# Layer 2's plain-sum products: one f32 matmul replaced by three 16-bit matmuls

### What is the reference?

```python
def _L1_gnn_ref(x, adj_a, adj_b, W_sa, a_sa, W_gcnb, b_gcnb, Wa, ba, Wb, bb):
    type_sum_a = adj_a @ x
    type_sum_b = adj_b @ x
    attn_a = sigmoid(concat([type_sum_a, x]) @ Wa.T + ba)
    attn_b = sigmoid(concat([type_sum_b, x]) @ Wb.T + bb)
    h = x @ W_sa
    scores = (h @ a_sa[0, :Hd])[:, None] + (h @ a_sa[0, Hd:])[None, :]
    e = where(adj_a != 0, exp(-leaky_relu(scores, 0.01)), 0.0)
    x_a = (e / (sum(e, axis=1, keepdims=True) + 1e-05)) @ h
    x_b = adj_b @ (x @ W_gcnb) + b_gcnb
    return sigmoid(attn_a * x_a + attn_b * x_b)
x = layernorm(x + _L1_gnn_ref(x, adj, adj, ...))
```

### What was edited?

Z is no longer copied out as f32. ACT takes its high 16-bit part, scaled, and a new DVE operation (`take_low1`) subtracts that from PSUM and writes the low part; the next chunk's plain sums wait for the latter. The weights get high, low and scaled high parts (`w1_parts`), made in the first chunk by `gate_weights` on DVE at steps 1, 5 and 6, with a maximum over partitions on POOL and the high part on ACT at step 5. The parts live where ACT's degree sums had their scratch output; that output goes to `wg`, after DVE has read it for the parts. Each pair of L862 matmuls becomes six 16-bit ones. Scales move into columns, and the row sum's rounding is now two operations. Left out of the diff are the allocation of `s1col`, the new semaphores, and a wait of the load of `b1row` that changes its semaphore; the rest is whole. `weight_scale`, of which the diff shows a part, is a chain of short DVE operations, each waiting for the one before it.

```diff
--- before.py
+++ after.py
@@ -169,6 +169,8 @@
         banks = (prod, small)
         z16 = zt[:, :, :].bitcast(F16).rearrange("p s (k n) -> p s k n", k=2)
         w0_parts = [tile.bitcast(F16).rearrange("p (k d) -> p k d", k=2) for tile in (biasg[:, :], t[:, 1, :], w02[:, 0, 0:D])]
+        w1_parts = spill[:, 0:6 * (D + 3)].bitcast(F16).rearrange("p (j k d) -> p j k d", j=3, k=2)
+        wg_bytes = wg[:, :, :].rearrange("p k d -> p (k d)").bitcast(F8)[:, 0:NP // 2]
         w2_parts = zone[:, 2 * NB * P:2 * NB * P + 6 * (D + 1)].bitcast(F16).rearrange("p (j k d) -> p j k d", j=3, k=2)
         junk = [t[:, 0, i * P:(i + 1) * P].bitcast(BF16) for i in range(2)]
@@ -411,6 +414,8 @@
             g.memset(adj_t[:, :, N:NP], 0.0).then_inc(adj_padded, 1)
             pool.wait_ge(adj_padded, 1)
             shifted_deviation(HALVES - 1, 0, cshift[:, :])
+            pool.wait_ge(s1_made, 1)
+            g.partition_all_reduce(s1col[:, 1:2], s1col[:, 0:1], P, bass.bass_isa.ReduceOp.max).then_inc(s_pool, 1)
 
             n = [0]
@@ -423,7 +428,7 @@
             def degree_roots(p):
 
                 two = slice(2 * p, 2 * p + 2)
-                pool.wait_ge(rows_summed, p + 1)
+                pool.wait_ge(rows_summed, 2 * p + 2)
                 column(g.tensor_scalar(r3[:, two], rowsum[:, two], 1.0, None, ALU.add))
                 column(g.tensor_scalar(r3b[:, two], r3[:, two], 1e-30, None, ALU.max))
                 column(g.tensor_tensor(out=r3x[:, two], in0=r3b[:, two], in1=mhalf[:, 0:2], op=ALU.pow))
@@ -583,11 +588,12 @@
 
                 m, part = divmod(k, 2)
                 if k == 0:
+                    act.wait_ge(w1_rest, 2)
                     act.wait_ge(adj_padded, 1)
                     act.wait_ge(unpacked, len(BITS) * (HALVES - DIRECT))
                 wait(act, deg_part, k)
-                a.activation(spill[:, :], adj_t[:, m, part * (NP // 2):(part + 1) * (NP // 2)],
-                             ACT.Copy, scale=1.0 / EDGE, accum_out=degp[:, part * NB + m:part * NB + m + 1]).then_inc(deg_part, 1)
+                a.activation(wg_bytes, adj_t[:, m, part * (NP // 2):(part + 1) * (NP // 2)],
+                             ACT.Copy, scale=1.0 / EDGE, saturate=False, accum_out=degp[:, part * NB + m:part * NB + m + 1]).then_inc(deg_part, 1)
 
             def tanh_gates(unit):
@@ -613,7 +619,7 @@
                 width = widths(c)
                 act.wait_ge(z_done, Q * (c + 1))
                 act.wait_ge(prod_done, NB + 4 * c)
-                a.activation(zt[:, :, 0:width], PZ[:, :, 0:width], ACT.Copy).then_inc(zt_ready, 1)
+                a.activation(z16[:, 0, :, 0:width], PZ[:, :, 0:width], ACT.Copy, scale=ZS).then_inc(zt_ready, 1)
 
             def take_ut(c):
@@ -665,6 +671,10 @@
                             middle_block(q)
                         if q == 1:
                             cap(GROUPS[1], GROUPS[2])
+                        if q == 5:
+                            act.wait_ge(s1_made, 7)
+                            a.activation(w1_parts[:, 0, :, 0:D + 2], wg[:, :, 0:D + 2], ACT.Copy,
+                                         scale=s1col[:, 3:4]).then_inc(w1_high, 1)
                         if q == 8:
                             last_blocks()
                     if c > 0 and q == (2 if c == 1 else 1):
@@ -850,16 +860,18 @@
             def attention_products(unit):
 
                 c, place = divmod(unit, 2)
-                pe.wait_ge(zt_ready, ZT1 + c + 1)
+                pe.wait_ge(z_low, c + 1)
                 pe.wait_ge(ut_ready, c + 1)
                 wait(pe, mixed, 2 * unit)
                 if unit == 0:
                     pe.wait_ge(y_done, NB)
-                    pe.wait_ge(w1_centered, 4)
+                    pe.wait_ge(w1_rest, 3)
                 for b in range(2):
                     at = (2 * place + b) * P
                     for k in range(2):
-                        mm(quad[:, 2 * b, 0:D + 3], zt[:, k, at:at + P], wg[:, k, :], start=(k == 0), stop=(k == 1))
+                        for i, (part, wpart) in enumerate(((0, 0), (0, 1), (1, 2))):
+                            mm(quad[:, 2 * b, 0:D + 3], z16[:, part, k, at:at + P], w1_parts[:, wpart, k, :],
+                               start=(k == 0 and i == 0), stop=(k == 1 and i == 2))
                     for k in range(2):
                         ins = mm(quad[:, 2 * b + 1, 0:D + 1], ut[:, k, at:at + P], wsa[:, k, :], start=(k == 0), stop=(k == 1))
                     ins.then_inc(prod_done, 1)
@@ -872,7 +884,7 @@
                 if q == 0 and c == 0:
                     pe.wait_ge(zlo_ready, HALVES - 1)
                 if q == 0 and c > 0:
-                    pe.wait_ge(zt_ready, ZT1 + c)
+                    pe.wait_ge(z_low, c)
                 for mi in range(2):
                     for f in range(2):
                         for part in range(2):
@@ -970,7 +982,7 @@
 
             def layer2(c, cp, width):
                 if first(c):
-                    pe.wait_ge(zt_ready, ZT2)
+                    pe.wait_ge(z_low, CH)
                     spots = {0: lambda: attention_products(HALVES - 1), 4: weight_sums}
                 else:
                     p = 2 * c - 2
@@ -1119,6 +1131,30 @@
                 link(v.tensor_scalar(col[:, 3:4], col[:, 3:4], 2.0 ** 14, None, ALU.mult))
                 link(v.tensor_scalar(col[:, 4:5], col[:, 3:4], factor, None, ALU.mult))
                 link(v.tensor_scalar(col[:, 5:6], col[:, 2:3], 2.0 ** -14 / factor, None, ALU.mult))
+                if signal is s1_made:
+                    link(v.tensor_scalar(col[:, 6:7], col[:, 3:4], ZS, None, ALU.mult))
+                    link(v.tensor_scalar(col[:, 7:8], col[:, 5:6], 0.5, None, ALU.mult))
+
+            def gate_weights(n):
+                if n == 1:
+                    v.tensor_reduce(s1col[:, 0:1], wg[:, :, 0:D + 2], AX.XY, ALU.max, apply_absolute_value=True).then_inc(s1_made, 1)
+                    v.memset(w1_parts[:, 0, :, D + 2:D + 3], 0.5).then_inc(w1_rest, 1)
+                    v.memset(w1_parts[:, 1, :, D + 2:D + 3], 0.0)
+                if n == 5:
+                    weight_scale(s1col, s1_made, 2, XS * ZS)
+                if n == 6:
+                    dve.wait_ge(w1_high, 1)
+                    v.scalar_tensor_tensor(out=w1_parts[:, 1, :, 0:D + 2], in0=wg[:, :, 0:D + 2], scalar=s1col[:, 3:4],
+                                           in1=w1_parts[:, 0, :, 0:D + 2], op0=ALU.mult, op1=ALU.subtract).then_inc(w1_rest, 1)
+                    dve.wait_ge(w1_rest, 1)
+                    v.tensor_scalar(w1_parts[:, 2, :, :], w1_parts[:, 0, :, :], ZS, None, ALU.mult).then_inc(w1_rest, 1)
+
+            def take_low1(c):
+
+                width = widths(c)
+                dve.wait_ge(zt_ready, ZT1 + c + 1)
+                v.scalar_tensor_tensor(out=z16[:, 1, :, 0:width], in0=z16[:, 0, :, 0:width], scalar=-1.0 / ZS,
+                                       in1=PZ[:, :, 0:width], op0=ALU.mult, op1=ALU.add).then_inc(z_low, 1)
 
             def first_weights_max():
                 dve.wait_ge(w0_loaded, 16 * 3)
@@ -1335,7 +1371,7 @@
                 dve.wait_ge(wx_loaded, 32)
                 center_rows(link)
                 dve.wait_ge(w2_loaded, 64)
-                v.tensor_scalar(biasg[:, :], biasg[:, :], XS, None, ALU.mult).then_inc(prep_read, 1)
+                v.tensor_scalar(biasg[:, :], biasg[:, :], s1col[:, 4:5], None, ALU.mult).then_inc(prep_read, 1)
                 dve.wait_ge(prep_read, 1)
 
             def mask(g):
@@ -1382,26 +1418,30 @@
                                 ALU.add).then_inc(cols_made, 1)
                 dve.wait_ge(cols_made, 4 + 3 * unit + 1)
                 dve.wait_ge(prod_done, NB + 2 * unit + 2)
-                v.scalar_tensor_tensor(out=gate[:, two, :], in0=quad[:, 0::2, D:D + 2], scalar=1.0 / XS, in1=xab[:, two, :],
+                v.scalar_tensor_tensor(out=gate[:, two, :], in0=quad[:, 0::2, D:D + 2], scalar=s1col[:, 5:6], in1=xab[:, two, :],
                                        op0=ALU.mult, op1=ALU.add).then_inc(gate_pre, 1)
                 v.tensor_tensor(den[:, two], quad[:, 1::2, D:D + 1].rearrange("p b o -> p (b o)"), ccol[:, 2 * unit:2 * unit + 2],
                                 ALU.add).then_inc(cols_made, 1)
                 for b in range(2):
                     v.tensor_tensor(t1[:, unit % 2 * 2 + b, :], quad[:, 2 * b, 0:D], biasg[:, :], ALU.add).then_inc(biased, 1)
                 v.tensor_scalar(rowsum[:, 2 * unit:2 * unit + 2], quad[:, 0::2, D + 2:D + 3].rearrange("p b o -> p (b o)"),
-                                MAGIC, MAGIC, ALU.add, ALU.subtract).then_inc(rows_summed, 1)
+                                2.0 / (D * XS * SHIFT * ZS), MAGIC, ALU.mult, ALU.add).then_inc(rows_summed, 1)
                 dve.wait_ge(cols_made, 4 + 3 * unit + 2)
                 v.reciprocal(den[:, two], den[:, two]).then_inc(cols_made, 1)
+                dve.wait_ge(rows_summed, 2 * unit + 1)
```

(18 more changed lines are left out.)

### What did one profiled run look like?

How to read it: one execution, slowest core, us unless ns; L and a number is a source line. 1 busy time by engine, 2 the same in 40 slices (tenths; PEclk the granted TensorE clock), 3 DMA queues, 4 the chain that set the end, 5 groups by cost and what they waited for, 6 DMA issues and landing times. The chain is left out here.

```text
span 901.2 us, 13791 instructions
## 1 busy us (share of the span) xinstructions
PE 862.2 (96%) x5208; PEld 530.7 (59%) x5208; DVE 594.1 (66%) x1591; ACT 451.0 (50%) x604; POOL 121.1 (13%) x249
## 2 busy tenths in 40 slices
PE   1989999999999999999999999999999999999995
PEld 1869888985445455545544554686455555675453
DVE  5677878779884767766677778576544443561557
ACT  2657556656896958868778779553100000000000
POOL 1001101102000130132022112122100000010112
PEclk9999999999999999999999999999999999999998
DMA  9999676411010010100000000000000000000012
GB/s 318 315 278 427 244 259 250 112 14 30 13 12 1 1 13 1 12 1 1 12 1 1 7 1 0 4 2 1 1 1 1 1 1 1 1 1 1 24 48 81
DMA packets 23692, 56.11 MB, mean 62 GB/s; under 512 B 8270, under 2 KB 17100, under 8 KB 21068
## 3 DMA queue, kind: packets, MB, share of 16 engines
q1 hardware_dynamic: 23626, 55.24, 19.2%
HBM read 51.81 MB, written 3.42 MB: 61 GB/s over the span
## 5 line engine op out<-in xcount | busy, mean ns | idle before, releaser
L896 PE MATMUL sum<-zone,xs 128*128 128x512 f16 (+1 forms) x1092 | 232.0, 364 | 0.5 <-DVE zt L1139 0.5
L789 PE MATMUL sum<-adj_t,xs 128*128 128x256 fp8e4 (+1 forms) x1688 | 229.9, 294 | 0.7 <-DVE adj_t L1200 0.7
L789 PEld LDWEIGHTS sum<-adj_t,xs 128*128 128x128 f16 x1688 | 165.4, 99 | 49.6 <-issue 1.0
L896 PEld LDWEIGHTS sum<-zone,xs 128*128 128x128 f16 x1092 | 106.6, 98 | 113.1 <-DVE zt L1139 1.0
L1363 DVE TENSOR_TENSOR zone<-zone 128x1024 f16<-128x1024 f32 (+1 forms) x91 | 104.4, 1148 | 96.6 <-ACT zone L539 96.6
L879 PE MATMUL sum<-adj_t,xs 128*128 128x512 fp8e4 (+1 forms) x728 | 158.9, 364 | 0.0
L539 ACT ACTIVATE zone<-zone 128x1024 f16<-128x1024 f32 (+1 forms) x91 | 90.3, 992 | 92.5 <-PE sum L896 83.8
L1353 DVE SCALAR_TENSOR_TENSOR zone<-zone,columns,adj_t 128x512 f32<-128x512 f32 (+1 forms) x182 | 120.9, 707 | 0.8 <-issue 0.7
L475 ACT ACTIVATE zone<-slb,columns 128x512 f32<-128x512 f32 (+1 forms) x182 | 114.7, 678 | 0.3
L879 PEld LDWEIGHTS sum<-adj_t,xs 128*128 128x128 f16 x728 | 71.1, 98 | 74.0 <-ACT zt L616 0.3
L385 POOL TENSOR_TENSOR little<-little 128x2 f32<-128x2 f32 x52 | 16.9, 325 | 625.8 <-DVE little L1212 374.6
(11 more groups left out here) (182 smaller groups left out, 851.1 us busy)
## 6 DMA issues: line engine op xcount, KB each, us to landing
zone<-in_adj_dram SPq DMA_DIRECT2D x19, 1663.5 KB, 7.8
adj_t<-in_adj_dram SPq DMA_DIRECT2D x4, 1600.0 KB, 8.9
out_dram<-x SPq DMA_DIRECT2D x6, 512.0 KB, 2.9
x<-in_x_dram SPq DMA_DIRECT2D x2, 1280.0 KB, 7.9
zone<-in_adj_dram SPq DMA_DIRECT2D x2, 832.0 KB, 8.8
zone<-in_adj_dram SPq DMA_DIRECT2D x2, 831.5 KB, 12.0
slb<-sl_rows SPq DMA_DIRECT2D x6, 256.0 KB, 4.7
zone<-in_adj_dram SPq DMA_DIRECT2D x1, 1455.6 KB, 8.4
```

Source lines behind the costliest of these rows:

```text
L789: ins = mm(bank[:, f, 0:width], parts[:, 2 * q + mi, part, f * P:(f + 1) * P], adj_t[:, 2 * q + mi, start:start + width], start=(is_first ...
L896: ins = mm(PA[:, f, 0:width], xs[:, 2 * q + mi, part, f * P:(f + 1) * P], wr[:, g % WRS, wpart, mi, 0:width], start=(q == 0 and mi == 0 an ...
```

### How long did it take before?

| | |
|---|---|
| time, median of 3 runs | 902.99 us (901.62 to 903.39) |
| the profiled execution | 903.29 us, span 901.2 us |
| PE busy | 862.2 us (96%) |
| DVE busy | 594.1 us (66%) |
| ACT busy | 451.0 us (50%) |
| PE busy, 200 to 300 us | 99.50 of 100 us |
| PE busy, 300 to 550 us | 250.00 of 250 us |
| PE busy, 550 to 600 us | 49.13 of 50 us |
| PE busy, 600 to 660 us | 58.64 of 60 us |
| granted clock | 1.00 from 100 to 800 us |

### What was predicted before the run?

PE was taken to bound the layer, busy without a gap from 300 to 550 us. The sum was 903 - 6 + 7.5 + 1.5 = 906 us, 8 times in 10 between 900 and 909.5 us.

### Faster or slower?

Change in run time: +1.0%.

The changed kernel takes 912.14 us (median of 6 runs, 910.29 to 915.70) against 903.52 us before (median of 6, 901.62 to 904.17): slower, ratio 1.0105, interval 1.0091 to 1.0120, so +8.6 us in the medians. The profiled execution of the changed kernel took 914.31 us, span 911.6 us, 10.4 us more than the span before. It is 2.2 us slower than the median, so sums taken from its trace come out above +8.6 us.

A forecast was written before the change was run, and what follows sets the result against it.

The forecast's parts named there:

- Matmul time saved: Products of L862: 104 f32 matmuls at 0.22 us become 156 16-bit ones at 0.108 us, about -6 us.
- ACT late by 4.6 us at step 5's high part of the attention weights and by 6 us at the copy of Z: First chunk: ACT waits for DVE's chain; L539 starts at 233.8 instead of 229.2 us, Z's copy some 6 us late.
- PE loses 7.5 us at the second chunk: Before the second chunk's plain sums: late copy of Z plus 1.3 us for the new low part, about +7.5 us.
- The low part "just fits" at later chunk ends: Later chunk ends: ACT's copy leaves 1.5 us before PE needs the bank, so a 1.22 us low part just fits.
- Last chunk, 1.5 us forecast: Last chunk: low part sits in a serial chain through norm and mix, where PE already waits 1.36 us; +1.5 us.
- The rival: First chunk: ACT and DVE catch up, only the low part is lost (+1.5 us), 900 us; faster by over 0.2%: chance 0.2.

### Why was the prediction right and wrong?

The prediction was that the kernel becomes slower, by 3 us, to 906 us, with 909.5 us as the upper end. It is slower by 8.6 us, 912.14 against 903.52 us. The direction and the main mechanism (ACT late in the first chunk) were right; the forecast size was less than half. Three terms were too small: the second chunk's start by 2 us, the later chunk starts, put at nothing, by 1.9 us, and the last chunk by about 2.5 us, all by the traces.

**The main cause, as measured.** The new weight parts are prepared in the first chunk, where ACT had almost no idle time left. ACT now waits for a chain of short DVE operations (5.11 us idle at step 5 instead of 2.36, and 1.43 us at step 6 instead of none) and copies the plain sums out 5.7 us late, and PE stands for 6.12 us and then works at half the clock for a while. With this preparation alone put on the kernel before (f32 products, no low part), the time was 911.93 us against 903.63; with the preparation two steps later in the changed kernel, and three degree sums moved to later chunks, it was 903.48 us. So the preparation costs some 8.3 us where it stands. The new low part of Z costs another 5.4 us (898.06 us when it was also left out), and the cheaper products give back 5.6 us (898.06 against 903.63 us).

**Matmul time saved, 6 us forecast: right, a little high.** A block costs PE 0.21 us less, 5.5 us over 26 blocks. The f32 matmuls stand in the trace as two records each, 0.22 us apart, so 0.88 us a block against 0.67 us for six 16-bit ones. The Trainium skill (FP8 and Floating Point Precision, TensorE Precision Notes) has true FP32 as four passes of high and low parts through the array, of which the change keeps three; the trace agrees, with 0.44 us for the pair of records of an f32 matmul, four times 0.11 us, against 0.33 us for three 16-bit matmuls.

**ACT late by 4.6 us at step 5's high part of the attention weights and by 6 us at the copy of Z: right.** The high part started 4.3 us later and the copy 5.7 us later (of which 0.3 us was there before the layer began).

**PE loses 7.5 us at the second chunk: mis-sized.** The lag grew by 6.6 us up to the start of the plain sums (from 0.3 to 7.0 us), somewhat less than forecast. What was left out is that an idle stretch also slows what follows: the next 24 matmuls took 8.04 instead of 5.18 us, with a granted clock of 0.50 from 272 to 278 us. With 26 matmuls put into the wait, whose results nobody uses, they took 5.19 us and the kernel 909.73 us, 2.4 us less. So this step costs 9.5 us, not 7.5. The Trainium skill (TensorE: Matmul & The Clock Gate, What's actually happening) says that half rate is the default and activity releases it; the trace agrees, with a granted clock of 0.50 behind 6.1 us without a matmul and 1.00 when they are filled.

**The low part "just fits" at later chunk ends, so it costs nothing there: wrong.** The check was made for one consumer, the next plain sums, and the cost came by another. The plain sums do start in time (337.52 us, with no wait). But DVE, with its mask behind the low part in its order, stood 0.90 us for the copy and worked 1.22 us on the low part ahead of its next mask, ACT's next high part waited for that mask (1.76 us idle), and ACT's copy of the weighted sums, behind it in ACT's order, came late for PE's weighted sums. Timeline of the changed kernel:

```profile
335.82 1.22 DVE L1156 SCALAR_TENSOR_TENSOR zt<-zt,sum 128x1024 f16<-128x1024 f16 x1 [0.90 <-ACT zt L622]
...
339.72 1.06 ACT L544 ACTIVATE zone<-zone 128x1024 f16<-128x1024 f32 x1 [1.76 <-DVE zone L1389]
...
342.09 1.00 ACT L629 ACTIVATE ut<-sum 128x1024 f32<-128x1024 f32 x1
...
343.15 2.27 PEld L908 LDWEIGHTS sum<-zone,xs 128*128 128x128 f16 x12 [0.78 <-ACT ut L629]
```

Each of four chunk starts cost 0.47 us, 1.9 us together; with the low part left out they cost nothing (282.37 against 284.22 us over the same stretch).

**Last chunk, 1.5 us forecast: mis-sized.** The longer wait ahead of the last unit was seen rightly (2.58 against 1.36 us). But in the profiled execution the clock fell behind it (0.50 from 630 to 632 us) and the last unit's matmuls took 4.67 us, against 3.07 us in the kernel whose earlier wait was filled, where it stayed up, so 1.6 us more. PE also lost 0.6 us at the chunk's start and 0.3 us ahead of each of the two units before the last. That is 4.0 us together. Two traces that differ in the low part alone differ by 3.2 us here, so most of it is the low part's.

By the trace, then, -5.5 + 9.5 + 1.9 + 4.0 = +9.9 us, and with the 0.3 us from before the layer 10.2 us; the lag behind the last unit is 10.1 us. The median moved by 8.6 us: the profiled execution was 2.2 us slower than it.

**The rival, that ACT and DVE catch up inside the first chunk and the kernel ends at 900 us: it did not happen.** It counted 2.3 us of ACT for a step without a degree sum; from step 6 on each step has one and takes 3.7 us (251.95 to 255.69), and ACT has no idle time between the first degree sum and the copy in which it could catch up. Nor did an experiment reach 900 us with the low part in place: with the preparation out of the way the kernel took 903.48 us, and 898.06 us only when nothing computed the low part.

### What did the runs show of the hardware that was not expected?

The clock fell even behind a short idle stretch: 2.58 us ahead of the last unit in the changed kernel, as its windows show,

```profile
628.00:630.00 2.00, 0.12 (x1) 0.14 (x2) 2.00 (x9) 2.00 (x6) 0.23 (x1) 0.94 0.00 0
630.00:632.00 2.00, 2.00 (x9) 1.50 (x8) 2.00 (x4) 1.68 (x5) 0.00 (x0) 0.50 0.00 0
```

and 2.57 us in the kernel with the preparation two steps later (0.50 from 620 to 622 us). In the kernel with the second chunk's wait filled with matmuls the same stretch of 2.58 us was followed by full speed: its product at 627.78 us took 1.54 us a block, and the next 48 matmuls of 512 columns began at 630.85 us. So behind some 2.6 us of idle time the clock fell in two of the three profiles that have it, while behind 4.7 and 6.1 us it fell in the one profile of each. Behind the 1.36 us of the kernel before it stayed at 1.00. The slower runs of the changed kernel had a lower mean granted clock: 0.994 at 910.29 us, 0.992 at 911.03 us, 0.990 at 913.12 us and 0.988 at 915.70 us. Whether the wait ahead of the last unit makes this spread is not shown: the runs of the kernel before go the same way, from 0.998 at 901.66 us to 0.992 at 906.03 us.

A chain of dependent one-column DVE operations runs at 0.19 us a link, close to the 0.2 us that was estimated (starts at 231.71, 231.89, 232.08, 232.28 us in the changed kernel, each operation about 0.15 us long). Six of them, 1.1 us, hold back another engine for longer than one 128x512 operation of DVE does (0.68 us).
